# RWKV-style mixer on one Trainium2 core: scores, inverse, value and turned keys laid out by token chunk, u and y scores in two banks

## The chip, the cores and the metric

The kernel runs on one core of one Trainium2 chip. The metric is device time in microseconds of one launch. The kernel before takes 5772.64 us (median of 3 runs, 5771.64 to 5780.34).

## What is computed

The reference adds to its input a time mixer and a mixture of experts, both on the normed input. Only the mixer is touched. Its core is a recurrence over 4096 tokens of 2 sequences, with 16 heads of 32 channels:

```python
def step(S, inp):
    r_, w_, k_, v_, kk_, b_ = inp
    sab = jnp.einsum('bhvk,bhk->bhv', S, kk_)
    S = S * jnp.exp(w_)[:, :, None, :] + sab[..., None] * b_[:, :, None, :] + v_[..., None] * k_[:, :, None, :]
    y = jnp.einsum('bhvk,bhk->bhv', S, r_)
    return (S, y)
```

r, w, k, v, kk and b come from projections of shifted and mixed tokens; y is normed by head, gets a bonus of r, k and v, is gated and projected. All is fp32.

## The kernel before

The mixer works on tiles of 128 rows: 64 tokens of each of the two sequences. Channels lie on partitions in four groups (G) of 128, so that a group of 32 partitions (head(h)) is one head. The 64 tokens are two chunks (NC) of 32, which gives 16 units (U) of group, sequence and chunk, each with four heads on its four partition groups. Inside a chunk the recurrence is a triangular system: scores of the queries "u" (kk) and "y" (r) against the keys "b" and "k", the inverse of the triangular part by five doubling stages (S1, S2, S4, S8, S16), and then, chunk by chunk (c = 0, 1), sums of values, of the old state and of the solved u.

Work is staged over turns. One turn, `step`, holds five stages of five tiles: N norms rows, A projects, B makes scores, C inverts and carries the state, D norms and projects y. A loop of 28 turns runs twice, with turns written out before and behind it. Each engine has its own list of steps in the order written out in `on_tensor`, `on_vector`, `on_scalar`, `on_gpsimd` and `on_sync`, and takes them strictly in this order. The step lists DVE_STEPS (L258) and its neighbours name them; a step's end adds one to its engine's semaphore, and a wait names a step. "C.S2" is a matmul step on TensorE and the copy of its result on ScalarE, "C.t2" the turn of 32x32 blocks on VectorE between them, "C.b2" the subtraction on GpSimd.

PSUM has eight banks. The table BANK (L278) lists for each bank its tenants in order, and with each the step that reads it out; `clear` (L345) makes TensorE wait for the reader of the tenant before. Scores: `score` (L1034) multiplies queries and keys, tile by tile on the diagonal (rows and output of head h both on partition group h), u and y apart, in groups of three or two units (UNITS), alternately into bank 4 and bank 5. `mask_scores` (L380) copies a group with four predicated copies, one for each block of eight queries, from its bank to the tile "raw"; so u has six groups and y six. While VectorE masks one bank, TensorE can fill the other. The inverse stages (L1008) run on banks 6 and 7 and turn half of their tiles by two partition groups. `turn_keys` (L491) turns v and two key tiles by 32x32 blocks on VectorE. `turn_sum` (L485) turns the b part of the u scores, after which GpSimd makes the first estimate (L943). On VectorE the step "A.min" (L500) comes after it, ScalarE's logarithms "A.lp" (L795) and "A.lns" (L802) follow "A.min", and VectorE's scan (L529), the key factors (L516) and the output sum "D.acc" (L504) follow those. D.normed (L449) reads bank 4, D.gated (L461) bank 5.

## Time and profile before

| | |
|---|---|
| median of 3 runs | 5772.64 us |
| profiled execution, span | 5775.8 us |
| TensorE busy | 5259.2 us, 91% |
| VectorE busy | 4204.0 us, 73% |
| ScalarE busy | 2201.8 us, 38% |
| GpSimd busy | 1796.5 us, 31% |
| mixer | the first 27 of 40 slices |
| predicated copies of scores | 3072, 816.9 us |

The profile is of one execution whose span is 5775.8 us. Matmuls are pipelined, so a group's shown length reaches beyond the start of the next group; the distance between two starts is what a group costs TensorE. An fp32 matmul shows as two instructions.

### The profile page before, as it was taken

The page shows a single profiled execution, that of the slowest core. Times are in us where ns is not written, and L with a number is a line of the kernel's source. Part 1 is how long each engine was busy: PE and PEld are TensorE (multiplying, and loading weights), DVE is VectorE, ACT ScalarE, POOL GpSimd, SP SyncE. Part 2 cuts the span into 40 slices and gives each one's busy share as a digit, 9 for nine tenths or more (in the row PEclk, how much of TensorE's full clock was granted, in tenths as well). Part 3 has the DMA queues.
Part 4 walks back from the last instruction along what each step waited for, and adds up shares of the span by engine and source line. Part 5 has one row for each costly group of instructions (what it writes and reads, how often), then busy time and mean ns, then how long its engine had stood idle before and what let it go on. Part 6 is the DMA issues. An engine that isn't in the chain of part 4 may idle for free. (4 is left out here: it accounts for less than half of the span.)

```text
span 5775.8 us, 251562 instructions
## 1 busy us (share of the span) xinstructions
PE 5259.2 (91%) x113736; PEld 4407.2 (76%) x113736; DVE 4204.0 (73%) x9420; ACT 2201.8 (38%) x4251; POOL 1796.5 (31%) x1348
## 2 busy tenths in 40 slices
PE   6899989989999899999899998994699999999999
PEld 5777777777777777777777777773588888888887
DVE  6788887788887788877788887784655665654632
ACT  3444444444444444444444444441122122122121
POOL 1222222222222222222222222222354364363351
PEclk9999999999999999999999999997799999999999
DMA  1000000001000000000010000002032131131220
GB/s 63 23 20 20 24 18 20 23 19 26 19 20 24 19 20 24 19 24 20 18 26 19 22 22 18 22 17 76 22 97 61 52 97 61 59 97 54 74 82 22
DMA packets 142721, 211.06 MB, mean 37 GB/s; under 512 B 27088, under 2 KB 93776, under 8 KB 141136
## 3 DMA queue, kind: packets, MB, share of 16 engines
q1 hardware_dynamic: 126288, 144.39, 8.7%
q0 software_dynamic: 15360, 50.48, 3.0%
q8 instruction: 903, 14.79, 1.1%
q14 instruction: 170, 1.39, 0.1%
HBM read 144.08 MB, written 50.72 MB: 34 GB/s over the span
## 5 line engine op out<-in xcount | busy, mean ns | idle before, releaser
L392 DVE COPY_PREDICATED time_raw<-time_known,w_bank 128x96 f32<-128x96 int32 (+6 forms) x3072 | 816.9, 274 | 226.8 <-PE w_bank L1043 140.9
L909 POOL TENSOR_TENSOR time_grow<-time_eye,time_grow 128x512 f32<-128x512 f32 x256 | 371.8, 1452 | 1142.1 <-DVE time_grow L418 1142.1
L1028 PE MATMUL w_bank<-time_ew,time_grow 32*32 32x64 f32 x32768 | 404.8, 219 | 160.0 <-issue 143.6
L1028 PEld LDWEIGHTS w_bank<-time_ew,time_grow 32*32 32x32 f32 x32768 | 351.1, 104 | 198.8 <-issue 155.9
L2118 PE MATMUL moe_bank<-moe_w,moe_hid 128*128 128x256 f32 x2048 | 451.9, 380 | 0.0
L2118 PEld LDWEIGHTS moe_bank<-moe_w,moe_hid 128*128 128x128 f32 x2048 | 386.3, 190 | 51.0
L1043 PE MATMUL w_bank<-time_keys,time_queries_u 32*32 32x160 f32 x8192 | 365.5, 311 | 36.4 <-issue 26.8
L661 ACT COPY time_ew<-w_bank 128x1024 f32<-128x1024 f32 x192 | 194.0, 1010 | 469.8 <-DVE time_grow L418 469.4
L2084 PE MATMUL moe_bank<-moe_hT,moe_w 128*128 128x256 f32 x1536 | 362.0, 385 | 1.7 <-ACT moe_hT L1925 1.7
L1043 PE MATMUL w_bank<-time_keys,time_queries_y 32*32 32x160 f32 x8192 | 329.5, 297 | 17.7 <-DVE time_mixed L507 15.9
L2118 PE MATMUL moe_bank<-moe_w_t,moe_hid 128*128 128x256 f32 x1536 | 341.8, 380 | 0.0
L2084 PEld LDWEIGHTS moe_bank<-moe_hT,moe_w 128*128 128x128 f32 x1536 | 290.5, 192 | 43.2 <-issue 5.2
L1043 PEld LDWEIGHTS w_bank<-time_keys,time_queries_u 32*32 32x32 f32 x8192 | 242.5, 109 | 102.0 <-issue 34.9
L1043 PEld LDWEIGHTS w_bank<-time_keys,time_queries_y 32*32 32x32 f32 x8192 | 233.7, 105 | 111.3 <-DVE time_k L527 37.2
L2118 PEld LDWEIGHTS moe_bank<-moe_w_t,moe_hid 128*128 128x128 f32 x1536 | 288.4, 190 | 37.4
L945 POOL TENSOR_TENSOR time_ew<-time_eye,time_ew 128x512 f32<-128x512 f32 x64 | 88.0, 1374 | 710.7 <-DVE time_ew L489 710.7
L405 DVE SCALAR_TENSOR_TENSOR time_lerp<-w_bank,time_maa,time_xx 128x128 f32<-128x128 f32 x1024 | 283.7, 339 | 20.7 <-PE w_bank L1097 19.0
L995 PE MATMUL w_bank<-time_xf,time_key_w 128*128 128x128 f32 x2048 | 286.0, 297 | 9.8 <-issue 8.6
L995 PEld LDWEIGHTS w_bank<-time_xf,time_key_w 128*128 128x128 f32 x2048 | 266.9, 210 | 30.6 <-issue 30.5
L995 PEld LDWEIGHTS w_bank<-time_xf,time_value 128*128 128x128 f32 x2048 | 259.3, 199 | 33.7 <-issue 33.4
L418 DVE STREAM_TRANSPOSE time_grow<-w_bank 128x512 f32<-128x512 f32 x256 | 182.7, 714 | 139.2 <-PE w_bank L1028 138.9
L995 PE MATMUL w_bank<-time_xf,time_receptance 128*128 128x128 f32 x2048 | 280.6, 286 | 0.0
(267 smaller groups left out, 11608.5 us busy)
## 6 DMA issues: line engine op xcount, KB each, us to landing
moe_w<-in_w SPq DMA_DIRECT2D x64, 512.0 KB, 5.4
moe_w<-in_w SPq DMA_DIRECT2D x32, 1024.0 KB, 5.6
mid_xn<-time_xn_rows SPq DMA_DIRECT2D x128, 129.0 KB, 2.6
time_x_rows<-in_x SPq DMA_DIRECT2D x128, 128.0 KB, 2.7
time_base<-in_x SPq DMA_DIRECT2D x128, 128.0 KB, 3.1
mid_acc<-time_mixed SPq DMA_DIRECT2D x128, 128.0 KB, 2.4
mid_scores<-time_rated SPq DMA_DIRECT2D x128, 2.0 KB, 1.7
moe_b<-in_b SPq DMA_DIRECT2D x8, 256.0 KB, 4.8
```

What stands on the lines that cost most here:

```text
L392: e.copy_predicated(by_raw[:, "uy".index(q), n0:n1, :, 0:8 * j + 8], known[:, "uy".index(q), :, :, mine].to_broadcast([P, n1 - n0, 2, 8 * ...
L405: e.scalar_tensor_tensor(grp(lerp, g), grp(BANK[f"delta{f}"], g), wt["maa"][:, f * G + g:f * G + g + 1], grp(xx, g), ALU.add, ALU.mult).th ...
L418: e.transpose(chunks(grow), rest_of(both_banks)).then_inc(dve.sem, dve.step(f"C.t{k}"))
L661: e.copy(col(got["ew"]), inv_bank).then_inc(act.sem, act.step(f"C.S{k}"))
L909: e.tensor_tensor(chunks(grow), every_unit(wt["eye2"]), chunks(grow), ALU.subtract).then_inc(pool.sem, pool.step(f"C.b{k}"))
L945: e.tensor_tensor(rest_of(out["ew"]), every_unit(wt["eye2"]), sum_of(out["ew"]), ALU.subtract).then_inc(pool.sem, pool.step("B.e1"))
L995: mm = e.matmul(ps[:, o * P:(o + 1) * P], weight[:, g * width + o * P:g * width + (o + 1) * P], rhs_of(g), start=g == 0 and (o == 0 or not ...
L1028: mm = e.matmul(both_banks[to, n * 2 * N + taken.start:n * 2 * N + taken.stop], by[rows, blk(n)], got["ew"][rows, n * 2 * N + taken.start: ...
L1043: mm = e.matmul(BANK[f"{q}{m}"][head(h), (n - n0) * 2 * KEYS:(n - n0 + 1) * 2 * KEYS], queries[q][head(h), blk(n)], keys[head(h), n * 2 * ...
L2084: got = e.matmul(up[bank][:, u * HT:(u + 1) * HT], weight[:, g, (2 * q + u) * P:(2 * q + u + 1) * P], rows[:, g], start=p not in UP_ADDS a ...
L2118: got = e.matmul(down[bank][:, u * HC:(u + 1) * HC], hid[part][:, k * HT + u * P:k * HT + (u + 1) * P], weight[:, k], start=p not in DOWN_ ...
```

## The change

It moves the scores, the inverse, the value and the turned keys from "a partition group is a head" to "a partition group is a token chunk".

- `score(m)` makes u and y of a group together: u from the rows of head h into bank 4, y from the rows two partition groups away into bank 5, for the four chunks on the four output groups. The order is u, y, u, y. There are six groups in all, each in both banks, where there were six for u and six for y.
- `mask_scores(m)` is one set of four predicated copies over both banks. It stands behind all of the turns of the older scores.
- v is projected straight into token rows ("value", 512 columns an instruction), copied to vT by ScalarE, turned back to channels by TensorE ("vch") and copied to v. The nearest keys kT and bT are copied by ScalarE to `close`, turned by TensorE into bank 3, and copied out by ScalarE. VectorE's `turn_keys` is gone.
- Stages 1, 2, 4 and 8 are issued in halves with other work between; the last stage writes the inverse by head again, in two halves ("C.S16a", "C.S16"). `from_values`, `u_of` and `from_solved` read one partition group and write another, in two or four banks; ScalarE's copy of the solved u is 512 elements wide, from four banks.
- The order of all engines and the tenants of the banks are new: all score groups now come ahead of B.ub and A.min on VectorE, "out" moves from bank 4 to bank 0 behind "sums", "key" to bank 1, "low_k" and "ma" to bank 3, and both queries are made first on GpSimd.

The core of the diff:

```diff
+GROUPS = [slice(0, 12, 4), slice(1, 12, 4), slice(2, 12, 4), slice(3, 12, 4), slice(12, 14), slice(14, 16)]
+LANES = 256
...
+            "D.bonus D.gated A.lerp20 A.lerp21 A.lerp22 A.lerp23 A.xf2 C.t8 C.uk C.yb C.yk B.s0.0 B.s0.1 B.s0.2 B.s0.3 "
+            "A.lerp30 A.lerp31 A.lerp32 A.lerp33 A.xf3 B.s1.0 B.s1.1 B.s1.2 B.s1.3 B.s2.0 B.s2.1 B.s2.2 B.s2.3 "
+            "N.shift N.var1 N.var2 B.s3.0 B.s3.1 B.s3.2 B.s3.3 B.s4.0 B.s4.1 B.s4.2 B.s4.3 B.s5.0 B.s5.1 B.s5.2 B.s5.3 B.ub "
+            "A.min C.z0 A.scan A.wmk A.g1 A.p2 A.fk A.kkn D.acc C.rows0 C.shrunk0 C.state0 A.dq "
+            "C.z1 A.dk3 A.dk2 A.dk1 A.dk0 A.b A.k2 C.rows1 C.shrunk1 C.state1").split()
...
+            "A.carried A.x A.x_tile D.squares C.S1 A.mix B.vT D.lnv N.lnv D.rstd N.rstd B.v B.kT0 B.bT0 C.S2 D.affine0 D.affine1 D.affine2 "
+            "D.affine3 A.hid_g B.kT C.S4 B.bT A.hid_w A.hid_a C.S8 A.hid_kkk A.hid_mk C.S16 A.k A.exp_z A.tail A.tna A.tnma A.thmk "
...
+            "B.qu B.qy B.rk C.b1 C.b2 C.b4 C.faded0 C.b8 B.e1 B.us A.lt C.faded1 B.ys").split()
...
+            "A.x A.scored D.centre C.S1 A.mix B.value D.var A.delta D.gate C.S2 B.vch A.gate1 B.bonus B.kT A.low_wa C.S4 B.bT B.s0 "
+            "A.low_k C.S8 B.s1 A.key B.s2 C.S16a A.decay C.S16 B.s3 A.low2 B.s4a C.v0 B.s4 A.sums B.s5a C.z0 B.s5 C.u0 C.y0 D.out "
+            "C.v1 C.z1 C.u1 A.recept C.y1").split()
+        SCORED = [(f"s{m}", 4, dve, f"B.s{m}.{BLOCKS - 1}") for m in range(len(GROUPS))]
+        SOLVED = [[(f"solve.u{c}.{h}", 2 + h, act, f"C.u{c}") for c in range(NC)] for h in range(HG)]
...
+            ("sums", 0, act, "A.lns"), ("out", 0, dve, "D.acc"),
+            ("mix", 1, act, "A.mix"), ("delta2", 1, dve, "A.lerp23"), ("key", 1, dve, "A.kkn"), ("recept", 1, act, "A.r"),
+            ("value", 2, act, "B.vT"), ("delta3", 2, dve, "A.lerp33"), ("decay", 2, act, "A.tail"), ("aaa", 2, act, "A.tna"), *SOLVED[0],
+            ("rated", 3, dve, "A.rated"), ("delta0", 3, dve, "A.lerp03"), ("gate1", 3, act, "A.hid_g"), ("kT", 3, act, "B.kT"),
+            ("bT", 3, act, "B.bT"), ("low_k", 3, act, "A.hid_mk"), ("ma", 3, act, "A.tnma"), *SOLVED[1],
+            ("centre", 4, dve, "D.normed"), ("vch", 4, act, "B.v"), ("bonus", 4, dve, "B.bonus"), *SCORED, *SOLVED[2],
+            ("var", 5, act, "D.lnv"), ("gate", 5, dve, "D.gated"), *((f"{n}+", 5, steps, reader) for n, _, steps, reader in SCORED),
+            *SOLVED[3],
...
+            def mask_scores(m):
+
+                mine_ = range(U)[GROUPS[m]]
...
+                    e.wait_ge(dve.sem, dve["C.yk"])
+                e.wait_ge(pe.sem, pe[f"B.s{m}"])
+                got_ = by_score[:, :, 0:len(mine_) * KEYS].rearrange("p i (m k) -> p i m k", k=KEYS)
...
                     e.copy_predicated(
...
+                        by_raw[:, :, GROUPS[m], 0:8 * j + 8],
+                        known[:, :, :, mine].to_broadcast([P, 4, len(mine_), 8 * j + 8]),
+                        got_[:, :, :, mine]).then_inc(dve.sem, dve.step(f"B.s{m}.{j}"))
...
                 turn_rest(8)
...
+                turn_scores([(1, "uk"), (2, "yb"), (3, "yk")])
+            if Bs:
+                mask_scores(0)
             if A:
                 lerp_of(3)
...
+                mask_scores(1)
+                mask_scores(2)
...
+                mask_scores(3)
+                mask_scores(4)
+                mask_scores(5)
                 turn_sum()
             if A:
                 floor_decay()
...
             if Cs:
                 turn_z(0)
...
+                e.copy(corr[:, :].rearrange("p (h s) -> p h s", h=HG), solved_banks).then_inc(
                     act.sem, act.step(f"C.{n}{c}"))
...
             def value_arrived():
...
                 e.wait_ge(pe.sem, pe["B.value"])
-                e.copy(col(v), col(BANK["value"])).then_inc(act.sem, act.step("B.v"))
+                e.copy(col(out["vT"]), col(BANK["value"])).then_inc(act.sem, act.step("B.vT"))
...
+            def value_turned():
+                if "B.bonus" in dve.was:
+                    e.wait_ge(dve.old, dve.ago("B.bonus"))
+                e.wait_ge(pe.sem, pe["B.vch"])
+                e.copy(col(v), col(BANK["vch"])).then_inc(act.sem, act.step("B.v"))
+
+            def close_keys(name, s):
+                if "B." + name in pe.was:
+                    e.wait_ge(pe.old, pe.ago("B." + name))
+                e.wait_ge(dve.sem, dve["B.kk3" if s else "B.kb3"])
+                e.copy(chunks(close[name]), key_units(s, 3)).then_inc(act.sem, act.step(f"B.{name}0"))
+
+            def keys_turned(name):
+                if "C.y1" in pe.was:
+                    e.wait_ge(pe.old, pe.ago("C.y1"))
+                e.wait_ge(pe.sem, pe["B." + name])
+                e.copy(col(out[name]), col(BANK[name])).then_inc(act.sem, act.step("B." + name))
...
+            if Bs:
+                value_turned()
+                close_keys("kT", 1)
+                close_keys("bT", 0)
             if Cs:
                 inverse_of(2)
             if D:
                 affine_of()
+            if A:
+                hidden_gate()
+            if Bs:
+                keys_turned("kT")
             if Cs:
                 inverse_of(4)
-            if A:
-                hidden_gate()
+            if Bs:
+                keys_turned("bT")
+            if A:
                 hidden_wa()
             if Cs:
...
             if Bs:
+                queries_u()
+                queries_y()
                 receptance_keys()
...
+            def last_stage(half):
...
+                        for r in range(2):
+                            row, m = 2 * half + (r + h) % 2, g * HG + h
+                            to = (row % 2) * 512 + (inverse_at(row, g) % SU) * N
+                            mm = e.matmul(both_banks[head(h), to:to + N], grow[head(row), blk(m)],
+                                          got["ew"][head(row), (2 * m + 1) * N:(2 * m + 2) * N],
+                                          start=True, stop=True, skip_group_check=True)
+                mm.then_inc(pe.sem, pe.step("C.S16" if half else "C.S16a"))
+
+            def score(m, *which):
+
+                slots = range(U)[GROUPS[m]]
+                if which[0] == 0:
...
+                    clear(e, f"s{m}+")
                     e.wait_ge(dve.sem, dve["B.kk0"])
...
+                    e.wait_ge(pool.sem, pool["B.qy"])
+                else:
+                    e.wait_ge(pe.sem, pe[f"B.s{m}a"])
+                for i in which:
+                    g, h = divmod(slots[i], HG)
+                    for j in range(HG):
+                        for q, name in enumerate("uy"):
+                            rows, n = head(other_pair(h) if q else h), unit_of(g, j)
+                            mm = e.matmul(by_score[head(j), 2 * q:2 * q + 2, i * KEYS:(i + 1) * KEYS],
+                                          queries[name][rows, blk(n)], by_key[rows, n],
                                           start=True, stop=True, skip_group_check=True)
-                    mm.then_inc(pe.sem, pe.step(f"B.{q}{m}"))
+                mm.then_inc(pe.sem, pe.step(f"B.s{m}" if i == len(slots) - 1 else f"B.s{m}a"))
...
+                        for i in range(B):
+                            b_ = (i + h) % B
+                            j, m = b_ * NC + c, g * HG + h
+                            mm = e.matmul(sums[head(h), b_ * G + g, 0:3], got["vT"][head(j), blk(m)],
+                                          passed(by_values, q0, q0 + 3, m, j), start=g == 0, stop=False, skip_group_check=True)
+                mm.then_inc(pe.sem, pe.step(f"C.v{c}"))
...
+                for g in range(G):
                     for h in range(HG):
...
+                        for i in range(B):
+                            b_ = (i + h) % B
+                            j = b_ * NC + c
+                            mm = e.matmul(solved_banks[head(j), h, blk(g)],
+                                          invT[head(h), blk(inverse_at((j + TURN * (g // 2)) % HG, g))],
+                                          rhs[head(h), blk(b_ * G + g)], start=True, stop=True, skip_group_check=True)
                 mm.then_inc(pe.sem, pe.step(f"C.u{c}"))
...
+                        for i in range(B):
+                            b_ = (i + h) % B
+                            j, su = b_ * NC + c, b_ * G + g
+                            mm = e.matmul(sums[head(h), su, 1:3] if turn % 2 == 0 else sums[head(h), su, 0:3:2],
+                                          corr[head(j), blk(h * G + g)], passed(by_solved, q0, q0 + 2, g * HG + h, j),
+                                          start=False, stop=True, skip_group_check=True)
...
+                for g in range(*part_):
+                    mm = e.matmul(BANK["value"][:, :], grp(xf[3], g), wt["value"][:, g * C:(g + 1) * C],
+                                  start=g == 0, stop=g == G - 1)
+                return mm
+
+            def turn_value():
+                clear(e, "vch")
+                e.wait_ge(act.sem, act["B.vT"])
+                for g in range(G):
+                    mm = e.transpose(grp(BANK["vch"], g), grp(out["vT"], g), wt["ident"][:, :])
+                mm.then_inc(pe.sem, pe.step("B.vch"))
+
+            def turn_keys(name):
+                clear(e, name)
+                e.wait_ge(act.sem, act[f"B.{name}0"])
+                for g in range(G):
+                    mm = e.transpose(grp(BANK[name], g), grp(close[name], g), wt["ident"][:, :])
+                mm.then_inc(pe.sem, pe.step("B." + name))
...
+                value_of(0, 1)
             if Cs:
...
+            if Bs:
+                value_of(1, 2)
...
+            if Cs:
+                inverse_stage(1, 1)
...
+            if Cs:
+                inverse_stage(2, 1)
+            if Bs:
+                turn_value()
             if A:
                 low("gate1", 0)
...
                 bonus_of()
             if Cs:
                 inverse_stage(4, 0)
+            if Bs:
+                turn_keys("kT")
+            if A:
+                low("low_wa", 1)
+            if Cs:
                 inverse_stage(4, 1)
...
+            if Bs:
+                turn_keys("bT")
+                score(0, 0, 1, 2)
             if Cs:
                 inverse_stage(8, 0)
...
             if A:
                 low("low_k", 2)
                 clear(e, "key")
...
+                key_of(0, 1)
+            if Cs:
+                inverse_stage(8, 1)
+            if A:
+                key_of(1, 2)
+            if Bs:
+                score(1, 0, 1, 2)
             if A:
                 key_of(2, 4).then_inc(pe.sem, pe.step("A.key"))
...
+                score(2, 0, 1, 2)
+            if Cs:
+                last_stage(0)
             if A:
                 decay_of()
...
+            if Cs:
+                last_stage(1)
+            if Bs:
+                score(3, 0, 1, 2)
             if A:
                 low_second()
...
+                score(4, 0)
             if Cs:
                 from_values(0)
+            if Bs:
+                score(4, 1)
             if A:
                 key_sums()
+            if Bs:
+                score(5, 0)
             if Cs:
                 from_state(0)
...
+                score(5, 1)
+            if D:
+                clear_out()
+                out_of(0, 1)
             if Cs:
                 u_of(0)
...
+                out_of(1, 3)
...
                 from_solved(0)
...
+                out_of(3, 4).then_inc(pe.sem, pe.step("D.out"))
```

## Rows read from the trace of the kernel before

**Rows 1.** The page, part 1: busy us, share of the span and instructions of each engine.

```profile
PE 5259.2 (91%) x113736; PEld 4407.2 (76%) x113736; DVE 4204.0 (73%) x9420; ACT 2201.8 (38%) x4251; POOL 1796.5 (31%) x1348
```

**Rows 2.** Timeline of TensorE: start, length, line, shape, count. First and last whole turn.

```profile
105.11 0.66 PE L1122 MATMUL w_bank<-time_ident,time_xn_rows 128*128 128x128 f32 x4
...
3823.62 0.66 PE L1122 MATMUL w_bank<-time_ident,time_xn_rows 128*128 128x128 f32 x4
```

**Rows 3.** Table of windows, two turns: length, then busy time of each engine.

```profile
core 0: us, PE busy (x) PEld busy (x) DVE busy (x) ACT busy (x) POOL busy (x), PEclk, DMA share, GB/s
...
1937.50:2003.10 65.60, 60.30 (x1650) 50.36 (x1650) 47.30 (x122) 27.98 (x51) 13.11 (x11) 0.90 0.08 20
...
3033.90:3091.60 57.70, 54.36 (x1650) 44.85 (x1650) 49.96 (x126) 28.34 (x54) 16.23 (x13) 1.00 0.09 22
```

**Rows 4.** Waits of TensorE from 240 to 3900 us: total, times, longest.

```profile
PE w_bank L1028 <- issue: 150.7, 105, 2.5
...
PE w_bank L1043 <- DVE time_mixed L507: 15.5, 60, 0.5
```

**Rows 5.** Timeline of TensorE in the turn that starts at 3033.96.

```profile
3049.63 1.47 PE L1028 MATMUL w_bank<-time_ew,time_grow 32*32 32x64 f32 x128
3051.03 1.16 PE L1004 MATMUL w_bank<-time_xf,time_low_wa 128*128 128x128 f32 x8
...
3057.01 0.43 PE L1028 MATMUL w_bank<-time_ew,time_grow 32*32 32x64 f32 x25 [1.75 <-issue]
...
3068.98 1.83 PE L1043 MATMUL w_bank<-time_keys,time_queries_y 32*32 32x160 f32 x48
3070.64 1.50 PE L1056 MATMUL w_bank<-time_by_values,time_vT 32*32 32x96 f32 x64
3072.07 1.12 PE L1196 MATMUL w_bank<-time_sq,time_head_ones 128*128 128x512 f32 x2
3073.12 1.09 PE L1070 MATMUL w_bank<-time_by_state,time_state 32*32 32x64 f32 x64
3074.04 1.81 PE L1043 MATMUL w_bank<-time_keys,time_queries_y 32*32 32x160 f32 x48
...
3083.11 1.52 PE L1056 MATMUL w_bank<-time_by_values,time_vT 32*32 32x96 f32 x64
...
3091.62 0.33 PE L1122 MATMUL w_bank<-time_ident,time_xn_rows 128*128 128x128 f32 x1
```

**Rows 6.** Groups of VectorE by shape, 240 to 3900 us: busy, mean ns, idle before.

```profile
L392 DVE COPY_PREDICATED time_raw<-time_known,w_bank 128x192 f32<-128x192 int32 x480 | 178.8, 373 | 16.4
...
L392 DVE COPY_PREDICATED time_raw<-time_known,w_bank 128x48 f32<-128x48 int32 x480 | 95.4, 199 | 124.4 <-PE w_bank L1043 118.1
```

**Rows 7.** Timeline of VectorE in the same turn: D.normed, A.min, the scan.

```profile
3047.79 0.69 DVE L453 TENSOR_TENSOR time_mixed<-w_bank,time_sq 128x512 f32<-128x512 f32 x1 [0.26 <-ACT time_rstd L720]
...
3070.01 0.38 DVE L502 TENSOR_SCALAR time_e<-time_e 128x512 f32<-128x512 f32 x1
...
3077.42 1.25 DVE L533 TENSOR_TENSOR_SCAN time_csum<-time_restart,time_lp 128x528 f32<-128x528 f32 x1
```

**Rows 8.** Timeline of ScalarE in the same turn: B.v, C.S2, the affines.

```profile
3042.98 0.59 ACT L726 COPY time_v<-w_bank 128x512 f32<-128x512 f32 x1 [0.67 <-PE w_bank L995]
...
3047.69 0.99 ACT L661 COPY time_ew<-w_bank 128x1024 f32<-128x1024 f32 x1
3048.58 1.65 ACT L741 ACTIVATE time_mixed<-time_mixed,time_ln_b,time_ln_w 128x128 f32<-128x128 f32 x4
```

**Rows 9.** Timeline of GpSimd in the same turn: A.lt.

```profile
3074.74 1.18 POOL L950 TENSOR_TENSOR time_tail<-time_tail,time_lp 128x512 f32<-128x512 f32 x1 [1.01 <-ACT time_lp L799]
```

**Rows 10.** Timeline of TensorE behind two idle times in the turn from 1937.59.

```profile
1953.43 0.84 PE L1028 MATMUL w_bank<-time_ew,time_grow 32*32 32x64 f32 x43 [1.91 <-issue]
1954.19 2.08 PE L995 MATMUL w_bank<-time_hid_g,time_gate_w 128*128 128x128 f32 x8
...
1966.84 1.77 PE L1004 MATMUL w_bank<-time_xf,time_low_k 128*128 128x128 f32 x8 [2.59 <-DVE time_raw L392]
```

218 lines of the change are left out of this document (74 added, 144 removed), and 5 rows, old and new, of the table DVE_STEPS.

## The prediction

> **What bounds the kernel now.** I read the page first: TensorE is busy 91% of the span, VectorE 73% [rows 1]. The first two thirds of the span are the mixer, one turn of its pipeline after another. The timeline of TensorE gives the starts of the turns: from 105.11 to 3823.62 there are 62 of them, so 61 whole turns last 3718.51 us, 60.96 us each [rows 2]. The table of windows sets two turns side by side: a clean one (57.7 us, TensorE busy 54.4, clock 1.00, VectorE busy 50.0) and the worst (65.6 us, clock 0.90) [rows 3]. The waits of TensorE say who holds it up: over 60 turns 150.7 us is "issue", a wait for nothing that the profile shows, and the largest wait for another engine is 15.5 us [rows 4]. So the reader is to see an in-order TensorE queue that is nearly always fed; the other engines finish just before they are needed. A change here can gain by shortening TensorE's work and can lose by making it wait.
>
> **What TensorE's work becomes.** Score matmuls take 1.66 us for 48, 34.6 ns each, at 160 columns; value matmuls 1.43 for 64, 22.3 ns, at 96; state matmuls 0.92 for 64, 14.4 ns, at 64 [rows 5]. That is 0.21 ns a column: one row group per column group, four tiles at once. The inverse stage, also 64 columns but alternating two banks and turned tiles, takes 1.40 for 128, 10.9 ns [rows 5]. So more than four tiles do run at once, though a row group is then shared by two column groups. The change gives scores, values, u and y eight tiles (two row groups or four, two banks or four). I take half of 34.6 plus a little for the pair that the inverse stage shows not to go under 10: 20 ns. The 256 score instructions of a turn fall from 9.7 us (their groups, with the changes of tile shape) to 5.2, two value groups from 1.43 to 0.8 each, the two last products by 0.3 each. Added are three times four transposes; the four of x take 0.5 us (next group 0.5 after them), so 1.5. The value projection as eight 512-column instructions instead of 32 costs about 0.15 more, and the extra switches between whole and small tiles 0.8. Sum: -4.5 -1.3 -0.6 +1.5 +0.15 +0.8 = -3.9 us of work on TensorE. With nothing else late the clean turn would be 53.8.
>
> Bounds of the one unknown: at one tile per row group at a time 160 columns cost 2 x 34.6 = 69 ns (two row groups feed what four fed), at two per row group 34.6 (no gain), at four 17. I take the fast end since the inverse stage is the nearest row, and keep both others as rivals. The Trainium skill (TensorE: Matmul & The Clock Gate, Part 3) says that a weight load overlaps running matmuls only where its row group differs; by that rule the score order, which stays on two row groups, would be near the 69 ns. The inverse stage's 10.9 ns speaks against it.
>
> **What leaves VectorE.** By form, the predicated copy takes 199 ns at 48 elements and 373 at 192 [rows 6]: 1.21 ns an element and 141 fixed. Half as many copies, each twice as wide: 24 x 0.141 = 3.4 us less. The three transposes of values and keys go too (0.7 each, pitch 0.6): 1.8. VectorE's 50.0 becomes about 45. It did not bound the turn, so this by itself gains nothing.
>
> **What becomes late.** The new banks and orders add waits. I walk one turn from the start of x's transposes (time 0 = 3033.96), with the old durations, each result ready 0.1 us after its last instruction, and note where TensorE stands.
> - Stage 1 is split by other work and ends at 5.8, not 3.7; VectorE's first turn follows at 5.85 instead of 4.8, and D.normed ends at 15.3 (14.5 in the old turn [rows 7]). The turned value "vch" uses bank 4 after "centre", read by D.normed. TensorE is there at 13.15: **2.2 idle**.
> - ScalarE now does B.v, kT0 and bT0 (0.5 apart; B.v took 0.59 [rows 8]) ahead of C.S2, and B.v waits for vch. C.S2 moves from 13.7-14.7 [rows 8] to 17.6-18.6; stage 4 starts 18.7, **0.8 idle**.
> - "kT" takes bank 3 after "gate1", whose reader hid_g now stands behind four affines of 1.65 us [rows 8]: 20.4, **1.0 idle**.
> - Stage 4, cut in two around kT and low_wa, ends at 22.85 (old 17.1 [rows 5]). Behind it on VectorE: turn 0.7, D.bonus, D.gated, and the first scores need bank 5 from D.gated: 24.95, **1.75 idle**.
> - Stage 8 ends at 29.5. VectorE then turns it and three score tiles before the first masks (to 33.9). Scores now hold **both** banks, so group 1 waits for the masks of group 0: **3.6 idle** at 30.4. Group 2 waits 0.5 for the masks of group 1, which stand behind lerp3.
> - low2 waits for A.tail, queued behind invT, k and exp (43.3): **1.65**; the key sums for A.sq: **0.8**.
> - Group 5 ends at 49.4. Masks 1.35, B.ub 0.65, A.min 0.35, then on ScalarE lp 0.73 and the log of sums 0.6; "out" has moved to bank 0 behind exactly that log: 53.5, **4.1 idle**. In the old order min came at 36.4 and seven microseconds of masks lay between it and the scan [rows 7].
> - On GpSimd e1, us and A.lt (about 1.25 each, A.lt 1.18 [rows 9]) follow B.ub to 55.6; wmk to kkn take 3.1, then D.acc, C.rows0, C.y0, and from_values(1) starts at 60.25 against 56.9: **3.35**.
> - From there the old turn took 8.5 us to the next x (49.15 to 57.66 [rows 5]); the new one 7.6. Turn: **67.9 us**, with 19.7 idle and 48.2 of work.
>
> **The clock.** In the old turn from 1937.59, 1.91 us of idle time are followed by eight gate projections in 2.08 us, where eight of that size take 1.16 [rows 5], and 2.59 by low_k in 1.77 [rows 10]. Those two waits added about 1.3 and 1.6 us to the work behind them, and the turn's clock reads 0.90 [rows 3]. The walk has four waits longer than 1.91. Behind two of them (3.6 and 3.35) the chain runs through TensorE's own work: 1.5 each; the other two mostly delay ScalarE: 0.3 together. Of the "issue" time (2.5 us a turn [rows 4]) most falls into waits; I leave 0.3. Turn: 71.5.
>
> **The sum.** (71.5 - 60.96) x 61 = 643 us. The profiled execution spans 5775.8, 3.2 above the median of the three runs, so I set 643 on 5772.6: 5772.6 + 643 = about **6416 us**. The rest of the program (routing, experts) is untouched.
>
> **Rivals.**
> - The waits fall as walked but the clock does not: 67.9 + 0.5 a turn, (68.4 - 60.96) x 61 = +454, 6226 us. For: in the clean turn TensorE idles 1.75 us ahead of the end of stage 8 [rows 5] and the clock reads 1.00 [rows 3]. Against: both longer ones of [rows 10]. Chance 0.2.
> - Two tiles per row group is all there is: score groups stay at 34.6 ns, 4.3 us a turn more, all in the loop of score, mask, score: 6416 + 262 = 6680. For it: the inverse stage shows two and no more. Against it: nothing there shows two to be the limit, as 10.9 ns is also what its shorter instructions may need to be issued. Chance 0.15. One at a time: +12.8 a turn, 7200 us; rows 5 speak against it; 0.04.
> - **Faster**: the readers are done before TensorE arrives, as they are now [rows 4]. It decides if the path from group 5 of the scores over min and log to "out", and that from D.normed over B.v to stage 4, take less than TensorE's work beside them (5 and 2 us less than walked). Then 3.9 us of work go from each turn: 5772.6 - 238 = 5535. For: the old turn fits its chains to 0.2 us. Against: the chains are counted in code order with measured durations. Chance 0.08.
> - No difference, part of the waits eaten by the gain: 0.02. That the change does not do what it says (the pairs do not run side by side) is the second rival.
>
> **How the numbers follow.** Forecast 0.51, then 0.2, 0.15, 0.04, 0.08, 0.02. Steps of the walk may be off by 0.2 us each, a few of them on the chain, and the clock by 2 us a turn: 6250 to 6600 around the forecast. The range takes in the clock rival and the two-tile rival: 6080 to 6720. Outside stay the faster rival, the 7200 case and the tails. A measurement of this kernel tells about 0.2% from no change; faster 0.08, same 0.02, slower 0.90.
>
> **What would show it.** Right: turns of about 71 us; TensorE near 70% busy in the mixer; waits of TensorE led by the log of key sums (out), by the predicated copy (scores) and by D.normed (vch); score groups of 48 in about 0.95 us; VectorE near 45 us a turn; granted clock under 0.95. Wrong: turns under 60 us; a score group of 48 at 1.7 us or more; "issue" still leading the waits. What would break it most is a shorter path than walked through ScalarE's queue, since five of the ten waits hang on it.

## The result and the profile after

The changed kernel takes 6983.1 us (median of four runs, 6974.8 to 6992.2) against 5776.5 for the kernel before on the same chip: a ratio of 1.209, 95% interval 1.206 to 1.211. The forecast was 6416 with a range up to 6720. The direction was right; the loss is 1207 us where 643 were expected.

The page of the changed kernel, busy time by engine and the granted clock in 40 slices (each digit in tenths), answers to [rows 1]:

```profile
span 6990.4 us, 249253 instructions
...
PE 5670.6 (81%) x112968; PEld 4453.5 (64%) x112968; DVE 3941.7 (56%) x7691; ACT 2393.6 (34%) x4571; POOL 1864.3 (27%) x1348
...
PEclk8788888888888878777888888888867999999999
```

TensorE issues 768 instructions fewer than before and is busy 411 us longer. The clock line says where most of that comes from: it reads 7 or 8 tenths through the whole mixer.

The timeline of TensorE, x's transposes in the first and the last whole turn, answers to [rows 2]:

```profile
115.16 0.66 PE L1198 MATMUL w_bank<-time_ident,time_xn_rows 128*128 128x128 f32 x4
...
4998.12 0.66 PE L1198 MATMUL w_bank<-time_ident,time_xn_rows 128*128 128x128 f32 x4
```

61 turns in 4882.96 us, 80.05 us each (before 60.96): (80.05 - 60.96) x 61 = 1164 of the 1214 us between the two profiled spans. The table of windows, a good turn, a bad one and the mixer as a whole, answers to [rows 3]:

```profile
2042.20:2118.20 76.00, 58.20 (x1638) 43.40 (x1638) 45.90 (x99) 31.51 (x59) 17.33 (x13) 0.89 0.07 17
2513.80:2602.20 88.40, 68.17 (x1639) 49.61 (x1639) 42.61 (x96) 30.50 (x56) 14.53 (x11) 0.75 0.06 15
...
240.00:4900.00 4660.00, 3642.75 (x95102) 2731.02 (x95100) 2660.43 (x5693) 1827.00 (x3365) 998.20 (x755) 0.82 0.07 16
```

The two turns hold the same work. They differ by 10 us of TensorE's busy time, by 2.4 us of idle time and by the clock, 0.89 and 0.75. The last stretch, from 240 to 4900 us, has 464 instructions of the out product, eight a turn, so 58 turns: 62.8 us busy and 17.5 idle in each. The same sum for the kernel before (240 to 3900 us, 60 turns, 3366.0 us busy) gives 56.1 and 4.9.

The waits of TensorE from 240 to 4900 us (total, times, longest) answer to [rows 4]:

```profile
PE w_bank L1190 <- ACT time_sq L816: 305.3, 58, 5.3
PE w_bank L1087 <- DVE time_raw L406: 212.8, 98, 3.5
PE w_bank L1087 <- DVE time_mixed L485: 90.6, 58, 1.6
PE w_bank L1170 <- DVE time_mixed L471: 86.3, 58, 2.0
PE w_bank L1103 <- DVE time_grown L453: 68.4, 41, 1.7
PE w_bank L1047 <- issue: 54.0, 94, 2.3
```

These are waits that the prediction walked, the last row apart, which is a wait for nothing that the profile shows: out (L1190) for the log of the key sums, scores (L1087) for the predicated copies and for D.gated, vch (L1170) for D.normed, the second value sums (L1103). The timeline of the turn from 2042.24 shows their places; score groups and short pieces are left out:

```profile
2057.47 0.66 PE L1170 MATMUL w_bank<-time_ident,time_vT 128*128 128x128 f32 x4 [1.49 <-DVE time_mixed L471]
...
2061.01 0.84 PE L1047 MATMUL w_bank<-time_ew,time_grow 32*32 32x64 f32 x64 [1.00 <-ACT time_ew L655]
...
2068.92 1.90 PE L1024 MATMUL w_bank<-time_xf,time_low_k 128*128 128x128 f32 x8
...
2077.83 0.29 PE L1087 MATMUL w_bank<-time_keys,time_queries_u 32*32 32x160 f32 x1 [3.43 <-DVE time_raw L406]
2078.80 3.35 PE L1015 MATMUL w_bank<-time_xf,time_key_w 128*128 128x128 f32 x16
...
2100.64 2.07 PE L1190 MATMUL w_bank<-time_output,time_mixed 128*128 128x512 f32 x2 [5.31 <-ACT time_sq L816]
2102.64 0.89 PE L1135 MATMUL w_bank<-time_rhs,time_invT 32*32 32x32 f32 x64
2103.46 3.54 PE L1190 MATMUL w_bank<-time_output,time_mixed 128*128 128x512 f32 x4
...
2107.71 1.12 PE L1190 MATMUL w_bank<-time_output,time_mixed 128*128 128x512 f32 x2
...
2110.51 1.01 PE L1103 MATMUL w_bank<-time_by_values,time_vT 32*32 32x96 f32 x64 [1.67 <-DVE time_grown L453]
```

Score group 1 begins at 2077.83 and the next work at 2078.80: 48 instructions in 0.97 us, 20 ns each. The tiles do run side by side. The key product behind it takes 3.35 us for 16. In the clean turn of the kernel before, at clock 1.00, the same 16 take 1.95:

```profile
3058.36 1.95 PE L995 MATMUL w_bank<-time_xf,time_key_w 128*128 128x128 f32 x16
```

Behind the wait of 5.31, two instructions of the out product take 2.07 us and four take 3.54, and the last two, at full clock again, 1.12. That is 1.2 instead of 2.4 GHz. The half clock is not only behind the long waits: low_k at 2068.92, behind a wait of 1.56 us and score group 0, takes 1.90 us for eight, where eight of that size take 1.16 at full clock.

ScalarE's timeline ahead of that wait shows an operation that the walk did not have, the ACT_TABLE_LOAD:

```profile
2097.99 1.28 ACT L811 ACT_TABLE_LOAD   x1 [5.00 <-DVE time_e L511]
2099.29 0.72 ACT L811 ACTIVATE time_lp<-time_e,time_cols 128x512 f32<-128x512 f32 x1
2099.92 0.67 ACT L816 ACTIVATE time_sq<-w_bank,time_cols 128x512 f32<-128x512 f32 x1
```

ScalarE stands idle for 5.00 us until VectorE's min is there, and only then loads the table for the logarithm: 1.28 us in which nothing else can go on, since out waits for the second of the two logarithms. The kernel before has the same load; there min is done at 3070.39, before ScalarE comes to it, so no wait stood behind it:

```profile
3072.64 1.28 ACT L799 ACT_TABLE_LOAD   x1
```

### The profile page after: what moved, and what is told of

It is laid out like the page before. It is cut to its first block and busy times, and to the rows that moved or that the text cites. A ratio compares the mean times of both kernels' runs of the same rounds, so it can differ in the third digit from the quotient of the medians.

```text
span 6990.4 us, 249253 instructions
## 1 busy us (share of the span) xinstructions
PE 5670.6 (81%) x112968; PEld 4453.5 (64%) x112968; DVE 3941.7 (56%) x7691; ACT 2393.6 (34%) x4571; POOL 1864.3 (27%) x1348
## 5 line engine op out<-in xcount | busy, mean ns | idle before, releaser
L406 DVE COPY_PREDICATED time_raw<-time_known,w_bank 128x192 f32<-128x192 int32 (+6 forms) x1536 | 603.9, 393 | 748.4 <-PE w_bank L1087 702.9
L1087 PE MATMUL w_bank<-time_keys,time_queries_u 32*32 32x160 f32 x8192 | 523.5, 343 | 369.5 <-DVE time_raw L406 238.8
L1190 PE MATMUL w_bank<-time_output,time_mixed 128*128 128x512 f32 x512 | 393.7, 886 | 324.9 <-ACT time_sq L816 321.0
L1087 PEld LDWEIGHTS w_bank<-time_keys,time_queries_u 32*32 32x32 f32 x8192 | 284.8, 115 | 527.4 <-DVE time_raw L406 349.9
L1087 PE MATMUL w_bank<-time_keys,time_queries_y 32*32 32x160 f32 x8192 | 524.2, 344 | 24.3 <-issue 24.3
L1047 PEld LDWEIGHTS w_bank<-time_ew,time_grow 32*32 32x32 f32 x24576 | 304.0, 110 | 159.1 <-issue 87.7
L1015 PE MATMUL w_bank<-time_xf,time_key_w 128*128 128x128 f32 x2048 | 400.3, 368 | 0.0
L1015 PEld LDWEIGHTS w_bank<-time_xf,time_key_w 128*128 128x128 f32 x2048 | 370.2, 276 | 27.1 <-issue 21.7
L1190 PEld LDWEIGHTS w_bank<-time_output,time_mixed 128*128 128x128 f32 x512 | 118.2, 270 | 413.7 <-ACT time_sq L816 341.3
L1015 PE MATMUL w_bank<-time_xf,time_receptance 128*128 128x128 f32 x2048 | 323.9, 314 | 17.8 <-DVE time_kkn L522 17.8
L1015 PEld LDWEIGHTS w_bank<-time_xf,time_receptance 128*128 128x128 f32 x2048 | 285.1, 219 | 41.7 <-DVE time_kkn L522 19.5
```

The costliest lines, as they stand in the source:

```text
L406: e.copy_predicated(by_raw[:, :, GROUPS[m], 0:8 * j + 8], known[:, :, :, mine].to_broadcast([P, 4, len(mine_), 8 * j + 8]), got_[:, :, :, ...
L1015: mm = e.matmul(ps[:, o * P:(o + 1) * P], weight[:, g * width + o * P:g * width + (o + 1) * P], rhs_of(g), start=g == 0 and (o == 0 or not ...
L1047: mm = e.matmul(both_banks[to, m * 2 * N + taken.start:m * 2 * N + taken.stop], by[rows, blk(m)], got["ew"][rows, m * 2 * N + taken.start: ...
L1087: mm = e.matmul(by_score[head(j), 2 * q:2 * q + 2, i * KEYS:(i + 1) * KEYS], queries[name][rows, blk(n)], by_key[rows, n], start=True, sto ...
L1190: mm = e.matmul(BANK["out"][:, :], grp(mixed, g), wt["output"][:, g * C:(g + 1) * C], start=g == 0, stop=g == G - 1)
```

## The experiments

The theory was that the lost time is the walked waits, and that more of it than forecast is the half clock behind them. The rival was that waits alone account for it, longer than walked or more of them. Medians below are in us; ratios are to the kernel before, run on the same chip each time. Changes in us are against 6983.1. The kernel before took 5757.0 to 5776.5 beside them, so changes are good to some 20 us.

### A.min early

```diff
                 mask_scores(3)
+            if A:
+                floor_decay()
+            if Bs:
                 mask_scores(4)
                 mask_scores(5)
                 turn_sum()
-            if A:
-                floor_decay()
```

> The changed kernel with one step moved on VectorE: A.min directly behind the masks of score group 3 instead of behind group 5 and B.ub. The walk (waits in series) expects the wait of TensorE ahead of the output projection for the log of key sums, 5.3 us a turn in the changed kernel, to fall under 1 us, and about 3 us of the turn to go (B.ub, then e1, us and A.lt on GpSimd stay behind group 5); with the clock that this wait takes down, 4.5 us: 180 to 275 us of 6983, so 6710 to 6800. The rival, that the single set of score banks alone sets the turn and the wait only moves to the next value sums, expects under 60 us.

Measured: 6858.1, ratio 1.191 (1.186 to 1.196), 125 us less. The wait ahead of out is gone. Its waits from 240 to 4600 us:

```profile
PE w_bank L1088 <- DVE time_raw L406: 194.3, 80, 3.5
PE w_bank L1104 <- DVE time_grown L453: 98.1, 30, 4.2
PE w_bank L1136 <- DVE time_rhs L447: 93.5, 57, 1.8
PE w_bank L1104 <- ACT time_yT L666: 87.6, 26, 4.2
```

Of the 5.3 us a turn ahead of out, 1.6 stand now ahead of u_of (L1136, 93.5 / 57), which had been hidden beneath, and the waits of the value sums (L1104) grew from 1.7 to 3.3 a turn. So a second chain (state sums, right sides, solve, state) ends close behind the first, and freeing the first gives less than the expectation's smallest gain of 183. The half clock did not go either, it moved: the out product falls from 6.2 to 5.0 us a turn, but the receptance product behind the grown wait rises from 5.0 to 5.5, and TensorE's busy time is 62.5 us a turn against 62.8.

### Unread products in three waits

```diff
+            def keep_warm(name, count):
+                clear(e, name)
+                for _ in range(count):
+                    e.matmul(BANK[name][:, :], wt["ident"][:, :], wt["output"][:, 0:C], start=True, stop=True)
...
+                keep_warm("mk", 3)
...
+                    keep_warm("solve.u0.0", 5)
...
+                    keep_warm("recept", 2)
```

The three calls stand ahead of score group 1, of the out product and of the second value sums.

> The changed kernel with ten matmuls of 512 columns added whose results nobody reads, in front of three of TensorE's waits (3 ahead of score group 1, 5 ahead of the output projection, 2 ahead of the second value sums), 9.6 us of added work a turn inside 3.4 + 5.3 + 2 us of waits. If the half clock behind the waits is what the forecast undersized, the granted clock rises from 0.82 to 0.9 or more in the mixer and 4 us a turn go: about 6740. If the waits alone make the turn, the time stays or rises by up to 1 us a turn: 6980 to 7050.

Measured: 6705.5, ratio 1.162 (1.158 to 1.167). Each product is two instructions of about 0.48 us (ten in 4.56), so TensorE got 9.6 us **more** to do in each turn, and the kernel became 278 us faster. The window from 240 to 4400 us has the clock at 0.90 instead of 0.82:

```profile
240.00:4400.00 4160.00, 3673.55 (x91517) 2619.71 (x91504) 2525.91 (x5406) 1739.85 (x3205) 956.71 (x718) 0.90 0.07 17
```

The out product, in its timeline, behind the ten instructions that fill its wait:

```profile
2051.81 4.56 PE L1278 MATMUL w_bank<-time_output,time_ident 128*128 128x512 f32 x10
2057.14 1.12 PE L1190 MATMUL w_bank<-time_output,time_mixed 128*128 128x512 f32 x2 [0.78 <-ACT time_sq L816]
2058.88 1.98 PE L1190 MATMUL w_bank<-time_output,time_mixed 128*128 128x512 f32 x4
```

1.12 and 1.98 in place of 2.07 and 3.54. The chain that releases out was not touched: the products and the wait left behind them take 5.33 us together, as long as the wait had been (5.31).

### y scores on the row group of the u scores

```diff
-rows, n = head(other_pair(h) if q else h), unit_of(g, j)
+rows, n = head(h), unit_of(g, j)
```

The y scores are then computed from the wrong head's rows; the amount of work is the same.

> The changed kernel with y scores taken from the rows of head h, as u is, so that both use the same four tiles of the array instead of eight; the y scores are then of the wrong heads, nothing else is left out. If eight tiles run at once in the changed kernel, a group of 48 score instructions goes from 0.97 us to about 1.65, 34 ns each, and the turn grows by 0.7 us for each of the five groups on the chain: +215 us, about 7200. If two tiles of a row group is the limit, no difference in either. If weights of one row group can't load beside its matmuls, 67 ns each and over +700 us.

Measured: 7490.3, ratio 1.299 (1.295 to 1.304), 507 us more. The timeline of a score group, its first sixteen instructions:

```profile
2082.74 0.50 PE L1087 MATMUL w_bank<-time_keys,time_queries_u 32*32 32x160 f32 x8 [3.43 <-DVE time_raw L406]
2083.01 0.50 PE L1087 MATMUL w_bank<-time_keys,time_queries_y 32*32 32x160 f32 x8
```

Eight instructions from 2082.74 to 2083.01, 34 ns each, as in [rows 5]; in the changed kernel eight take 0.135 us in the middle of a group at full clock, 17 ns. So this part of the change does what it says: two row groups feed eight tiles, and the rivals with two tiles or one at a time fall. It cost more than double what was expected. The likely reason is that the expectation took the scores at full clock, while the clock fell once more, to 0.75 in the mixer: from 2083.67 on, the same group takes 66 ns an instruction. The key product and the out product cost in a turn what they did before (6.4 and 6.3 us against 6.3 and 6.2).

### ScalarE's order: C.S2 and A.hid_g early

```diff
+            if Cs:
+                inverse_of(2)
             if Bs:
                 value_turned()
                 close_keys("kT", 1)
                 close_keys("bT", 0)
-            if Cs:
-                inverse_of(2)
+            if A:
+                hidden_gate()
             if D:
                 affine_of()
-            if A:
-                hidden_gate()
```

> The changed kernel with ScalarE's order turned: C.S2 ahead of B.v, kT0 and bT0, and A.hid_g ahead of the four affines. The walk expects TensorE's waits for C.S2 ahead of stage 4 (1.0 us) and for hid_g ahead of the turned keys (0.65 us) to go and 1.6 us a turn with them: -100 us, about 6885. The rival, that the chain passes elsewhere at this point (over B.v and the bonus), expects under 30 us.

Measured: 6886.0, ratio 1.195 (1.191 to 1.200), 97 us less, as expected. The waits of stage 4 for C.S2 and of kT for hid_g are no longer among its waits. What the walk said of this part of ScalarE's queue held.

### The Ln table early

```diff
+            if Ns:
+                log_second_var()
             if A:
                 log_decay()
                 log_key_sums()
-            if Ns:
-                log_second_var()
```

> The changed kernel with one step moved on ScalarE: the Ln of the second row variance (N.ln2), whose input is ready long before, goes ahead of A.lp, which waits for A.min. Its Ln table then loads in ScalarE's idle time instead of behind the wait. Theory (the table load of 1.28 us lies on the path A.min, A.lp, A.lns to the out product): 1.3 us a turn less, 61 turns, so about 80 us off 6983: 6870 to 6930; up to 130 off where the half clock behind that wait shrinks with it. Rival (the table load is hidden, the wait ends by something else): over 6960.

Measured: 6904.6, ratio 1.198 (1.195 to 1.201), 78.5 us less, near 61 x 1.28 = 78. The wait ahead of out falls from 5.3 to 4.0 us. Its timeline of ScalarE:

```profile
2140.01 1.28 ACT L820 ACT_TABLE_LOAD   x1
2141.31 0.29 ACT L820 ACTIVATE time_var<-time_var,time_cols 128x1 f32<-128x1 f32 x1
2144.02 0.72 ACT L811 ACTIVATE time_lp<-time_e,time_cols 128x512 f32<-128x512 f32 x1 [2.41 <-DVE time_e L511]
```

The load now lies in the idle time, and lp starts as soon as min is there.

### The key product ahead of score group 1

```diff
+            if A:
+                key_of(2, 4).then_inc(pe.sem, pe.step("A.key"))
             if Bs:
                 score(1, 0, 1, 2)
-            if A:
-                key_of(2, 4).then_inc(pe.sem, pe.step("A.key"))
```

> The changed kernel with one step moved on TensorE: the last two column groups of the key product (some 1.6 us of work) ahead of score group 1 instead of behind it, so that they run while VectorE reads score group 0 out of the two banks. Theory (the two banks of scores, which must be read before the next group, leave TensorE with nothing to do for 3.4 us): the wait falls to some 1.8 us, so 1.6 us a turn, 100 us, and with it part of the half clock: 6820 to 6890. Rival (VectorE's masks set the pace and the time comes back in front of score group 2): over 6940.

Measured: 6986.2, ratio 1.213 (1.210 to 1.216): no gain. The two rows of the waits (240 to 4500 us):

```profile
PE w_bank L1190 <- ACT time_sq L816: 284.4, 54, 5.3
PE w_bank L1087 <- DVE time_raw L406: 212.3, 106, 2.4
```

The longest wait for the copies falls from 3.5 to 2.4 us, but in a turn there are two of them and their sum does not fall (212.3 us over 54 turns, 3.9 each; 212.8 over 58, 3.7 each, in the changed kernel). That is what the rival said: VectorE's copies set the pace while a group of scores holds both banks, and work put in front of one group is missing in front of the next. A second thing stands beside it. From 240 to 4900 us TensorE's idle time fell from 1017 to 958 us, while its busy time rose from 3643 to 3702 at a clock of 0.78 instead of 0.82. Most of the idle time that was won went into half clock.

### All four orders, then with products

The next kernel has all four edits at once.

> All four changes of order at once: A.min behind mask group 3, C.S2 and A.hid_g early on ScalarE, the Ln table early, the key product ahead of score group 1. If the waits are separate, the parts add: 125 and 97 as measured, 80 and 130 as expected, 430 in all: 6550, and the clock of the mixer's turns near 0.90. If they stand for the same time (one wait taking the place of another): no better than 6700.

Measured: 6760.4, ratio 1.173 (1.170 to 1.177), 223 us less, where the parts alone gave 125, 97, 78 and 0. In the waits, 219.8 us for the copies and 199.3 for the state (L1104) remain, and the clock from 240 to 4500 us is 0.80, where the expectation had 0.90. Waits and chains overlap; the parts do not add, and the clock does not come back by order.

To that, unread products in five waits: the three above, two ahead of the turned value and two ahead of the turned b.

> The four orders and unread 512-column products of TensorE in five of its waits (3 ahead of score group 1, 5 ahead of the out product, 2 ahead of the second value sums, 2 ahead of the turned value, 2 ahead of the turned b). Clock theory: with the granted clock at 0.97 or more the turn comes to the walk of the prediction (67.9 us), less what the orders save (about 4 us), and plus what the products take beyond the waits they fill (2 to 4 us): 66 to 69 us a turn, 6080 to 6270. Rival (the walk itself is too short and the clock a small part): above 6450, at whatever clock.

Measured: 6563.5, ratio 1.140 (1.137 to 1.143). Another 197 us go although 13.4 us of work (28 instructions of 0.48) come to each turn, but the forecast of 6080 to 6270 is missed. Its rival, above 6450 with the walk too short, fits better. In its timeline a wait of 2.00 us ahead of score group 2, 57 times, is followed by half clock in most turns (decay product of eight in 1.90 and 2.08, where it takes 1.16). So four more products went there:

> The version with the four orders and unread products in five waits, and four more such products in a sixth: the wait of 2.0 us ahead of score group 2, behind which its trace shows the half clock until the out product (decay 1.90 us for eight, score group 3 in 1.5 us, low_second 2.1, key sums 2.1). Clock theory: the four products take the 2 us that were waited, and some 6 us a turn of half clock go: 6563 less 300 to 370, so 6190 to 6260, although 36 products of work in a turn that before had 30. Rival (what is left in that version is work and waits, and the products only add to it): 6563 to 6640.

Measured: 6606.7, ratio 1.149 (1.145 to 1.152): 43 us slower than without them. The half clock behind the group went (decay 288 ns an instruction on average, clock 0.95 in the mixer), but four products are eight instructions, 3.8 us, in a wait of 2.0. What the clock gave back, the surplus took. (The expectation's 36 and 30 products are instructions, and the 30 are 28.)

The same five places, with ScalarE's two changes only:

> The changed kernel with the two changes of ScalarE's order (C.S2 and A.hid_g early, the Ln table early) and the unread products in five waits, but with A.min and the key product where the change has them. If moving A.min still matters once the products fill the wait: slower than the version with all four orders (6563) by 40 to 100. If the products stand for the wait and A.min only moved it: within 30 of 6563.

Measured: 6484.2, ratio 1.126 (1.122 to 1.129), 79 us **faster** than with all four orders. Neither branch of the expectation had this sign. The windows of the two, all four orders first (columns as in [rows 3]):

```profile
240.00:4400.00 4160.00, 3943.59 (x95265) 2755.68 (x95256) 2649.18 (x5598) 1807.44 (x3315) 979.53 (x741) 0.90 0.07 18
```

and ScalarE's changes only:

```profile
240.00:4400.00 4160.00, 3915.88 (x96864) 2709.18 (x96865) 2649.31 (x5698) 1846.53 (x3376) 1003.90 (x756) 0.94 0.07 18
```

Without the products' own time, TensorE works 55.9 us a turn in the first and 54.0 in the second; idle are 3.8 and 4.2. Both have the same instructions of their own, so it is the clock, 0.90 and 0.94, that makes the difference. With the key product moved ahead of group 1, one wait of 2.0 us stands unfilled ahead of group 2, and the decay product behind it takes 408 ns an instruction on average. With the key product where the change has it, the waits for the copies stay at 0.9 us or less, and decay takes 288. That this move alone does it is not shown, as A.min was put back too. It is the fastest version of the changed layout here, and still 727 us slower than the kernel before (5757.0 beside it).

### Two controls

The same ten products in the kernel before, in about the same three places:

> Control: the kernel before with the same ten unread products in about the same three places (3 ahead of u score group 2, 5 ahead of the first solve, 2 ahead of the second value sums). There TensorE hardly waits and the granted clock is at 0.97 already, so they are plain work: ten at about 0.48 us, 4.8 us a turn, 61 turns: 5770 plus 240 to 300, 6010 to 6070. If the products helped for another reason than the changed kernel's waits and its clock, the kernel before would stay under 5900.

Measured: 6286.8, ratio 1.092 (1.089 to 1.095), 530 us more, 8.7 a turn. The expectation counted ten instructions where ten products are twenty; 61 turns of 9.6 us are 586. So it is plain work there, or nearly. And in the changed kernel, in one place where TensorE does not wait:

```diff
-                clear(e, "recept")
+                keep_warm("recept", 10)
                 recept_of(0, 1)
```

> The second control: the changed kernel with the same ten unread products (9.6 us of TensorE's time in a turn, as the kernel before showed with 8.7 us a turn for them) in one place where it does not wait, ahead of the receptance product. If it is the filled waits that bring the clock back, nothing is filled here and the products are plain work: 61 turns of 8.7 to 9.6 us, 6983 plus 530 to 585, so 7510 to 7570. If any added activity of TensorE in a turn lifts the clock wherever it stands: under 7200.

Measured: 7450.8, ratio 1.293 (1.291 to 1.295), 468 us more, 59 under the range for plain work and far from the 7200 of the other branch. The out product still shows the half clock there, behind the same wait. The group of the out product (count, busy us and mean ns, idle us before and its releaser) in this control:

```profile
L1190 PE MATMUL w_bank<-time_output,time_mixed 128*128 128x512 f32 x424 | 330.4, 897 | 279.0 <-ACT time_sq L816 279.0
```

and in the kernel with three filled waits:

```profile
L1190 PE MATMUL w_bank<-time_output,time_mixed 128*128 128x512 f32 x442 | 233.9, 631 | 38.1 <-ACT time_sq L816 37.9
```

The same products cost 468 us at one place and gain 278 at three others, 746 us apart. It is the filled waits that bring the clock back, not TensorE's activity as such, or only a little: the kernel's own work in this control is 61.1 us a turn against 62.8, and 61 x 1.7 = 104 is most of what is missing to plain work (61 x 9.6 = 586).

## Why the prediction was wrong, step by step

The kernels with products allow a sum of the own work in a turn: busy time less that of the products, over the number of turns (an eighth of the out instructions). The window of the kernel with products in six waits (columns as in [rows 3]):

```profile
240.00:4400.00 4160.00, 3997.57 (x95144) 2707.41 (x95143) 2636.57 (x5565) 1799.99 (x3300) 976.68 (x739) 0.95 0.07 18
```

and its group of unread products:

```profile
L1279 PE MATMUL w_bank<-time_output,time_ident 128*128 128x512 f32 x2042 | 968.7, 611 | 12.6 <-DVE time_kkn L522 12.2
```

456 out instructions lie in it, so 57 turns: (3997.6 - 968.7) / 57 = 53.1 us of the kernel's own work at a clock of 0.95. The changed kernel itself has 62.8. By the same sum the moves of order alone leave it at 61.7 to 62.7, three filled waits bring it to 57.1, and five to 54.0 with ScalarE's changes. So the 9.7 us come back where waits are filled and not where they are only moved.

| a turn, us | predicted | measured |
|---|---|---|
| own work near full clock | 48.2 | 53.1, at most |
| idle | 19.7 and 0.3 issue | 17.5, of it 2.3 issue |
| half clock | 3.3 | 9.7, at least |
| turn | 71.5 | 80.3 (80.05 by the starts) |

- **The clock** is the term that failed most. The prediction gave four long waits 1.5, 1.5 and together 0.3 us. Group for group the trace shows more: the key product 6.3 us a turn (367.4 / 58) against 4.1 with six waits filled, the out product 6.2 against 4.1 (360.8 / 58 and 235.5 / 57), low_k 2.0 against 1.2. It was sized from the two stretches of [rows 10]. The same turn has a third, its start, behind the longest idle time of the three:

```profile
1937.59 1.09 PE L1122 MATMUL w_bank<-time_ident,time_xn_rows 128*128 128x128 f32 x4 [3.85 <-PEq L341]
1938.47 3.62 PE L995 MATMUL w_bank<-time_xf,time_value 128*128 128x128 f32 x16
```

From 1937.59 to the group centre at 1943.72 it takes 6.13 us where the clean turn takes 3.58 (3033.96 to 3037.54): 2.55 lost behind one wait, not 1.5. The forecast also gave nothing to waits under 1.91 us. In the turn from 2042.24 the wait of 1.56 us, which comes after ones of 1.49, 1.00 and 0.65, is followed by low_k and eight of the key product at half clock, and score group 1 begins at 35.6 us of the turn, walked 34.0. And it gave out's wait next to nothing, though the out product stands in TensorE's own queue around the solve and ahead of the products of the solved u (2.07 and 3.54 us for 1.12 and 1.98). The step "Behind two of them (3.6 and 3.35) the chain runs through TensorE's own work: 1.5 each; the other two mostly delay ScalarE: 0.3 together" has 3.3 us where 9.7 were found: 6.4 x 61 = 390 us.
- **The work of TensorE**, second. The part that makes the sum of -3.9 us was near: the score groups were forecast at 0.95 us for 48 and took 0.97, and the kernels with filled waits show 55.6 before ((3919.3 - 582.5) / 60) and 53.1 after, 2.5 less. But the walk itself ended with 48.2 us of work where 54.4 less 3.9 is 50.5. The two did not agree, and the prediction did not notice it. The 4.9 us are then 2.3 of this, 1.2 since an average turn of the kernel before works 55.6 us and not the 54.4 of the clean one, and 1.4 since 2.5 were saved and not 3.9. Among the last are the value sums, 0.93 us each and not 0.8. 4.9 us a turn, 299 us.
- **The ten waits** hold in place and order, but the good sum is in part luck. Idle are 17.5 us against 20.0. Of the 17.5, 14.9 are waits that were walked, against 19.7, and 2.3 are "issue", against 0.3. Out is 5.3 (4.1 walked), the copies 3.7 (4.1), D.gated 1.6 (1.75), vch 1.5 (2.2), the second value sums 1.7 (3.35), low2 0.5 (1.65), the key sums nothing (0.8). TensorE came later than walked to several of them (in the turn from 2042.24 to vch at 13.7 and not 13.15, to out at 53.1 and not 49.4), and so waited less. In the turn from 2042.24 vch starts at 15.2 (walked 15.35), stage 4 at 18.8 (18.7), kT at 20.3 (20.4), the first scores at 24.9 (24.95) after a wait of 1.56 (1.75), group 1 after 3.43 (3.6). Three terms were wrong in it: the wait for the log of the key sums was 5.31, not 4.1, for the table load of 1.28 us, which the walk left out; the second value sums waited 1.67, not 3.35; and low2 waited 0.18, not 1.65, most likely because the half-clock key product had delayed TensorE ahead of it. Experiment by experiment, C.S2 and hid_g (97 us) and the table load (78) came out as their expectations sized them; moving A.min brought 125 where at least 183 were expected, for the chain under it had not been walked.
- **VectorE** falls as forecast, from 50 to 45.9 us in a turn. Of the signs, "TensorE near 70% busy in the mixer" missed: it is 78%, as work at half clock counts as busy.
- **The rivals.** "The clock does not fall" is refuted by the 0.82 of the mixer and by the kernel with products in three waits; "two tiles per row group" and "one at a time" by the 17 ns of a score instruction, against 34 with one row group. The Trainium skill (TensorE: Matmul & The Clock Gate, Part 3) lets a weight load overlap running matmuls only where its row group differs, and by that the prediction had put the scores near 69 ns; the traces do not agree in this case, as two row groups feed four column groups each at 17 ns, and one alone feeds four at 34. "Faster" fell with the first wait.
- **The range** ended at 6720 since the clock had only 2 us a turn of leeway and was varied downward, to a rival without a fall. Nothing beyond those 2 us covered a clock worse than forecast.

The step that failed is therefore the clock term, 3.3 us where 9.7 were found, and behind it the work of TensorE, 48.2 where 53.1 were found; the eight tiles and the places of the waits came as predicted. The 2.5 us less of idle time hid a part of both errors.

What stays open: how the 9.7 us divide among the single waits, and whether 53.1 at a clock of 0.95 is the last of it. Products in all of them together leave the clock at 0.95, and the four products added last cost more than they gave back.

## What to carry to other kernels

- Before giving an in-order TensorE queue shorter work but more things to wait for, walk the queue and count the gaps. Here gaps were paid for twice, as idle time and again as half clock in the work that follows, and the second part was over half of the first (9.7 to 17.5 us a turn), while a saving of 2.5 us of work was all there was to win. Closing or moving gaps by order gave back idle time; TensorE's busy time in a turn hardly changed (61.7 to 62.7 us against 62.8).
- A layout that takes two banks at once for each group loses the bank that the next group could have been written to while the last one was read. Moving the key product in front of a group did not bring that back here.
- To learn whether the clock is what costs, put unread products into one wait and then the same ones elsewhere; the difference is the answer. As a remedy they paid only in waits about as long as they were; four of them, 3.8 us in a wait of 2.0, cost 43 us.

## What was not expected of the hardware

- 9.6 us of added matmuls a turn made the kernel 278 us faster.
- A wait does not always show in the next group. After 3.43 us idle, score group 1 ran at full clock (0.97 us for 48) and the key product behind it at half; the drop comes later than the gap, so its price stands at another line than its cause.
- GpSimd's A.lt took 1.18 us at the median before ([rows 9]) and 2.21 after, with the same shape. In the changed order it starts within 0.02 us of VectorE's scan. GpSimd's timeline and VectorE's in the turn from 2042.24:

```profile
2100.13 2.21 POOL L971 TENSOR_TENSOR time_tail<-time_tail,time_lp 128x512 f32<-128x512 f32 x1
```

and

```profile
2100.11 1.26 DVE L542 TENSOR_TENSOR_SCAN time_csum<-time_restart,time_lp 128x528 f32<-128x528 f32 x1 [1.84 <-ACT time_lp L811]
2102.45 0.69 DVE L528 SCALAR_TENSOR_TENSOR time_tail<-time_thmk,time_tail 128x512 f32<-128x512 f32 x1 [1.08 <-POOL time_tail L971]
```

VectorE then waits 1.08 us for it. In a few turns, as here, it is the other way round, A.lt is short and the scan takes 1.0 us longer:

```profile
1787.56 1.17 POOL L971 TENSOR_TENSOR time_tail<-time_tail,time_lp 128x512 f32<-128x512 f32 x1
```

and

```profile
1787.55 2.29 DVE L542 TENSOR_TENSOR_SCAN time_csum<-time_restart,time_lp 128x528 f32<-128x528 f32 x1 [1.84 <-ACT time_lp L811]
```

With A.min early, A.lt starts 3.15 us after the scan did, when the scan is over, and takes 1.18 again (the scan takes 2.22 there, beside other work of GpSimd):

```profile
1728.12 1.18 POOL L972 TENSOR_TENSOR time_tail<-time_tail,time_lp 128x512 f32<-128x512 f32 x1
```

So it is the overlap that costs 1.0 us, and either engine may pay it. How the two hold each other up is not shown.
